# Paged attention: the next sequence's queries issued behind the value gathers instead of ahead of them

### Which function is being tuned?

```python
# B, S = 32, 32; D, HQ, HK = 128, 32, 8; PAGES, PSIZE, NPP = 64, 32, 16
q = _rope(_rmsnorm(q, q_norm_w), pos)          # projections of x, 32 heads
k = _rope(_rmsnorm(k, k_norm_w), pos)          # 8 key heads
kc = k_cache[block_table].reshape(bsz, L, HK, D)
vc = v_cache[block_table].reshape(bsz, L, HK, D)
k_all = jnp.concatenate([kc, k], axis=1)
v_all = jnp.concatenate([vc, v], axis=1)
k_all, v_all = jnp.repeat(k_all, rep, axis=2), jnp.repeat(v_all, rep, axis=2)
scores = jnp.einsum('bqhd,bkhd->bhqk', q, k_all) * SCALE
scores = jnp.where(valid[:, None, None, :], scores, -1e+30)
probs = jax.nn.softmax(scores, axis=-1)
o = jnp.einsum('bhqk,bkhd->bqhd', probs, v_all)
```

### What does the change do?

In every half, GpSimd issues the load of the next sequence's queries after the four gathers and the own values, where it issued it after the own keys and before its wait for the gathers. Buffers, sizes and semaphores stay as they are.

```diff
             for half in range(2):
                 pool.wait_ge(scored, (2 * n + half) * HALF - HALF + LEAD)
                 load_own_keys(pool, m, n, half)
+                pool.wait_ge(group_summed, 2 * n + half - 1 + LEAD)
+                gather_values(nc, pool, t, m, 2 * n + half, n, half)
                 if next_slot is not None:
                     load_queries(pool, m, n + 1, next_slot, half)
-                pool.wait_ge(group_summed, 2 * n + half - 1 + LEAD)
-                gather_values(nc, pool, t, m, 2 * n + half, n, half)
```

### What does the profiler show before the change?

The page is one execution under the profiler, slowest core; times in us unless marked ns, Lnnn a source line. Parts: engine busy times, 40 slices in busy tenths (PEclk is TensorE's granted clock), DMA queues, the critical chain, the costliest instruction groups (busy, mean ns, idle before and its releaser), DMA issues. The chain is left out here.

```text
span 1430.7 us, 30587 instructions
## 1 busy us (share of the span) xinstructions
PE 1364.0 (95%) x8343; PEld 1100.2 (77%) x8343; DVE 952.5 (67%) x2564; ACT 823.8 (58%) x2130; POOL 757.3 (53%) x970
## 2 busy tenths in 40 slices
PE   7999999999999999999999999998989998999998
PEld 5778888877888888888888888887868875565656
DVE  4687888876666776767667766766980007888627
ACT  4588989985555666656555655655422224555432
POOL 1187777795555655556555655553856641222021
PEclk9999999999999999999999999999999999999999
DMA  7543343357778787888788787874112150000372
GB/s 228 148 139 112 113 136 112 115 146 227 225 225 243 232 256 231 246 237 246 232 238 246 232 253 228 245 231 114 52 31 58 44 213 3 15 15 12 128 237 59
DMA packets 249435, 232.61 MB, mean 163 GB/s; under 512 B 30160, under 2 KB 210544, under 8 KB 247600
## 3 DMA queue, kind: packets, MB, share of 16 engines
q1 hardware_dynamic: 219088, 138.89, 33.3%
q0 software_dynamic: 30304, 93.20, 21.4%
HBM read 202.53 MB, written 29.44 MB: 162 GB/s over the span
## 5 line engine op out<-in xcount | busy, mean ns | idle before, releaser
L275 POOL DMA_INDIRECT gathered_values<-in_v,idx_now x256 | 261.1, 1020 | 113.9 <-issue 58.2
L911 DVE CUSTOM_DVE_ANT_0 wk<-psum,wk 128x544 f32<-128x544 f32 x256 | 185.6, 725 | 187.3 <-PE psum L759 179.7
L933 ACT ACTIVATE wk<-psum 128x512 f32<-128x512 f32 x256 | 152.9, 597 | 244.0 <-PE psum L825 244.0
L839 PE MATMUL psum<-wk,gathered_values 128*128 128x128 f32 x2048 | 271.9, 276 | 2.0 <-ACT wk L933 1.3
L839 PEld LDWEIGHTS psum<-wk,gathered_values 128*128 128x128 f32 x2048 | 249.6, 192 | 3.2 <-ACT wk L933 1.7
L442 POOL TENSOR_SCALAR roped<-raw,wk 128x128 f32<-128x128 f32 x320 | 195.3, 628 | 95.8 <-DVE raw L624 95.4
L771 ACT ACTIVATE wk<-wk,small 128x544 f32<-128x544 f32 x256 | 191.6, 748 | 26.8 <-DVE small L915 2.9
L758 PE MATMUL psum<-gathered_keys,qb 128*128 128x288 f32 x512 | 170.8, 415 | 16.5 <-DMA gathered_keys<-in_kT 8.7
L655 PE MATMUL psum<-w_high,x_high 128*128 128x512 f32 x384 | 158.3, 412 | 9.7 <-DVE w_low L565 9.7
L825 PE MATMUL psum<-ident,wk 128*128 128x128 f32 x1024 | 154.8, 274 | 0.4 <-DVE wk L891 0.3
L759 PE MATMUL psum<-gathered_keys,qb 128*128 128x256 f32 x512 | 152.7, 380 | 0.0
(11 more groups left out here) (258 smaller groups left out, 2539.0 us busy)
## 6 DMA issues: line engine op xcount, KB each, us to landing
gathered_keys<-in_kT SPq DMA_DIRECT2D x1024, 64.0 KB
q_dram<-stage_q SPq DMA_DIRECT2D x64, 256.0 KB, 2.3
qb<-q_dram POOLq DMA_DIRECT2D x64, 256.0 KB
gathered_values<-in_w SPq DMA_DIRECT2D x11, 1024.0 KB, 5.4
wo_raw<-in_wo SPq DMA_DIRECT2D x32, 256.0 KB, 2.6
big<-lag_dram SPq DMA_DIRECT2D x32, 256.0 KB, 5.8
v_dram<-stage_v SPq DMA_DIRECT2D x64, 64.0 KB, 2.1
k_dram<-stage_q SPq DMA_DIRECT2D x16, 256.0 KB, 2.4
```

Source lines behind the costliest of these rows:

```text
L275: pool.indirect_dma_start(out=value_block(m, half, k), out_offset=None, in_=t["v"].rearrange("a g k n -> (a g k) n"), in_offset=bass.Indir ...
L839: ins = nc.tensor.matmul(out_bank(j // HALF)[:, r * P:(r + 1) * P], value_block(m, slot, k)[:, r * D:(r + 1) * D], probs_t[:, j % 2, k * P ...
L911: nc.vector.tensor_tensor_reduce(out=masked[:, j % 2, :], in0=scores_bank(j), in1=mask[:, j // HK, :], scale=1.0, scalar=-3.0e38, op0=ALU. ...
L933: nc.scalar.activation(probs_t[:, j % 2, :], turned_bank(), ACT.Copy).then_inc(p_copied, 1)
```

### How long did it take before?

| | |
|---|---|
| median of 3 runs | 1426.99 us |
| lowest, highest | 1426.96, 1427.58 us |
| profiled execution, its own time | 1432.45 us |
| span of the profiled execution | 1430.7 us |
| mean granted TensorE clock | 0.992 |
| busy: PE, DVE, ACT, POOL | 95%, 67%, 58%, 53% |
| DMA queue of SyncE's issues (q1) | 138.89 MB, 33.3% of 16 engines' span |
| DMA queue of GpSimd's issues (q0) | 93.20 MB, 21.4% of 16 engines' span |

### Did it help?

The kernel needs nearly the same time, 0.27% more.

The changed kernel takes 1431.72 us (median, 1429.53 to 1436.18) beside 1427.94 us of the kernel before (1425.22 to 1432.19, in the same measurement): ratio 1.0027, 95% interval 1.0016 to 1.0037, so 3.8 us slower. The profiled execution has a span of 1434.4 us, against 1430.7.

A forecast was written before the change was run, and what follows sets the result against it. TensorE was taken to set the time, loads coming through while it works; 0 gained and about 10 halves x 0.25 us = 2.5 us lost gave 1429.5 us, range 1425.5 to 1442 us.

The forecast's parts named there:

- the sum: Whole attention stage: 0 gained, about 10 halves x 0.25 us = 2.5 us lost, ten and 0.25 being estimates.
- the own keys leave 0.56 us later: GpSimd's queue: own keys of the next half are issued behind the queries instead of ahead, 0.56 us later.
- the queries have time to spare: Queries' loads: they lose one half of lead (10 us) and still have about 16 us before their scores.
- nothing is gained: Page keys: gain would need some to finish earlier, their waits sum to 1.0 us in 400; faster by over 0.2% 0.12.
- Size of the own keys' delay: Own keys' load: 0.56 us later issue plus 256 KB ahead at half of 363 GB/s (1.4 us), some 2 us.
- Where the loss was put: Scores of about 10 of 62 halves: with small slack and own keys last, they lose some tenths, 0.25 us each.
- 1 to 2 us of slack: Ahead of a half's scores: whatever is last in the queue lands 1 to 2 us before it is needed.
- the half it took as its example: Half with scores beginning at 808.52 us: transfers all but ceased by 807, TensorE idle for 0.34 us.
- the waits for page keys: TensorE's waits for some page keys: 1.0 us in 400 us, so little to be had from their earlier finish.

### Why was the prediction right in its time and wrong in its mechanism?

**The main cause.** The change moves two things: the queries come one half later, and they stand ahead of the next own keys in GpSimd's queue instead of behind them. The order alone costs the time, as two runs show. With the kernel before and only the two issues swapped the time is 1432.13 us (ratio 1.0025), as slow as the changed kernel (1431.72 us, 1.0027); with the queries as late as in the change but the own keys ahead of them it is 1428.44 us (0.9993), as fast as the kernel before. Through what the order acts is known in part only: some of the loss stands in three halves in which GpSimd pauses, some in page keys of another queue that land later.

**The time.** The forecast was 1429.5 us, with 1425.5 to 1442 as its range and 0.40 for slower by over 0.2%. Measured was 1431.72 us, slower by 0.27%. The likeliest class, within 0.2%, had 0.48 and was narrowly missed. The loss was put at 2.5 us and is 3.8 us. That the two lie so near each other is in part luck, as the loss did not come about the way the sum had it.

**Steps that held.** No bytes are added; the own keys leave 0.56 us later; the queries have time to spare (in the changed kernel they land 10.4 us or more before their scores); nothing is gained.

**Size of the own keys' delay.** It was put at 2 us, from 0.56 us of issue and 256 KB at half the rate. The own keys landed 1.49 us before their scores (median) and now land 0.65 us before them, so 0.84 us later. The own keys and the queries are both issued while the queue still works off the gathers: the values land 3.9 us (median) after the own keys are issued in the kernel before, and 3.4 us after in the changed one. So the later issue need not add to the delay. 256 KB in 0.84 us would be 312 GB/s, near the whole 363 GB/s rather than half of it (an estimate).

**Where the loss was put.** It was to fall on some ten halves in which the own keys, now last in GpSimd's queue, would land after their need. They land after the page keys in only 3 of 62 halves, each right behind a pause of GpSimd (below). In the others the page keys of SyncE's queue land last, 0.22 us (median) before the scores, in both kernels. The prediction read 1 to 2 us of slack from the stretch in which the transfers had ceased; but the scores start 0.18 to 0.26 us after the last completion of the page keys in most halves (39 of 54 in the kernel before), although the transfers' rate has fallen a microsecond earlier. At the half it took as its example, the own keys had landed at 807.22 us, the page keys landed at 808.34, and the scores began at 808.52 after 0.34 us of idle time. It also took the waits for page keys as 1.0 us in 400 and passed over 5.8 us that the list of waits puts down to "issue". Those are waits for page keys too: in all 31 halves of the kernel before whose scores follow idle time, 16.5 us in sum, the scores start 0.09 to 0.37 us after the last page landed.

So there was no slack in the page keys. TensorE, 97 to 99% busy from 420 us on, is held back by a loop of loads: from a half's first scores to the first page issue for the half after next 9.07 us, from there to the landing of the last of the 16 pages 11.36 (7.5 of it goes on issuing them), from there to the scores 0.33. That is 20.76 us for two halves, 10.38 each, and a half takes 10.36. The sum has to come out, as each step starts where the last ends; that the loop binds is seen from how soon each step follows: the pages are issued 0.15 us after the scores end, and the scores start about 0.2 us after the landing. TensorE's own pace is close behind: halves that end without idle time mostly take 10.06 us.

**Where the loss is.** From half 2 to half 63 the profiled executions grew by 4.9 us (637.8 to 642.7). Two parts can be told apart.

The first is the pauses, which the prediction did not foresee. GpSimd pauses three times among its gathers. With the own keys last before the gathers the pause is 3.05 us ahead of the first gather instead of 1.70 us ahead of the second. The values come late, idle time ahead of the outputs rose from 2.0 to 5.4 us, and the own keys of the next half, issued late behind the gathers, land last. The three halves with a pause took 34.3 us instead of 31.2, so 3.0 of the 4.9 us stand there. With the two issues only swapped it is 3.6 of 6.6 us. But with six more loads ahead of the attention the changed kernel has the same pauses and they cost 0.6 us, while its stage grew by 4.1 us all the same. So the pauses add to the loss and are not all of it.

The second is the page keys. In the three kernels with the queries ahead they take 11.54 us to land (mean), in the three with the own keys ahead 11.43, and the scores start 0.41 us after that instead of 0.32. Half of these 0.20 us, over 62 halves, is 6 us, the pauses' part included. The groups all but touch: 11.49 us with the queries late but behind the own keys, 11.51 with the two issues swapped. With the queries' load cut in two and the own keys between the parts, against own keys ahead of both, the pauses are the same 1.63 us in both, the pages land 11.47 instead of 11.35 us after issue, and the time is 2.4 us longer (0.2 to 4.6). Why the pages of one queue complete 0.1 us later when two loads of another change places is not shown. The Trainium skill, DMA: Bandwidth & Descriptors, section "Queues, rings and completion order", has each DMA engine take a packet in turn from the queues that have work, and the completion of a load written only after that engine's earlier writes, of other queues too. The trace agrees in so far as, with a change on GpSimd's queue alone, the completions on SyncE's moved by some 0.1 us in the mean, and no run here goes further.

How much of the 3.8 us is due to each stays open; runs of one kernel scatter by as much as that (1425.22 to 1432.19 us for the kernel before).

### What carries over to other kernels?

On a queue that is still working off a backlog, these loads landed in their order of issue (the queries 0.8 us after the own keys, or, issued ahead of them, 0.4 us before them): put the load that is needed next ahead of a large one with time to spare, even if both are issued half a microsecond apart. Where one load paces the kernel, compute its loop (issue, landing, start, work) and set it beside the measured period before calling another engine the bound, and look at how soon each step follows the last; a microsecond with few bytes on the queues isn't slack if the completion has yet to come. When a move changes both when a load is issued and what it stands behind, try the two apart.

### What did the runs show of the hardware?

The pauses of GpSimd come every 13 halves at 7 loads a half (91 loads) and every 11 halves at 8 loads (88 loads), and six loads issued long before moved none of them. At 7 loads a half their length and place went by which load stood last before the gathers: 1.70 us ahead of the second gather behind the queries, 3.05 us ahead of the first behind the own keys. With the queries in two loads they were 1.63 us ahead of the second. Why is open.

The queries' load cut in two (192 and 64 KB), so one load more in each half on GpSimd's queue with no bytes more, cost 3.1 us (1428.25 beside 1425.15 us, ratio 1.0025, 1.0014 to 1.0037), nearly as much as the change itself, though GpSimd is idle for 47% of the span. Whether it is the count of loads or the smaller rows that cost it was not tried.
